# A new order of the attention steps on all engines, and the first expert table ahead of the late weight groups

**Trace summary.** The page is one execution under the profiler, slowest core; times in us unless marked ns, Lnnn a source line. Parts: engine busy times, 40 slices in busy tenths (PEclk is TensorE's granted clock), DMA queues, the critical chain, the costliest instruction groups (busy, mean ns, idle before and its releaser), DMA issues. The chain is left out here.

```text
span 394.4 us, 6321 instructions
## 1 busy us (share of the span) xinstructions
PE 325.8 (83%) x1642; PEld 252.8 (64%) x1643; DVE 236.0 (60%) x686; ACT 137.5 (35%) x264; POOL 132.4 (34%) x149
## 2 busy tenths in 40 slices
PE   3977988798959899759908896988999999729997
PEld 3545566666747578558706585766787877628775
DVE  3176558576596366994593657754455556336673
ACT  3344554556433634621403143212322322202221
POOL 4230236325273143826300752572322332300000
PEclk9999898889995989965957999999999999959999
DMA  5790030300003031311101442474333334076971
GB/s 174 227 348 2 2 91 18 106 2 0 2 0 106 0 122 41 106 57 57 54 14 41 137 161 83 148 240 162 126 113 118 111 108 138 14 256 235 285 221 67
DMA packets 28815, 42.31 MB, mean 107 GB/s; under 512 B 3499, under 2 KB 23415, under 8 KB 28792
## 3 DMA queue, kind: packets, MB, share of 16 engines
q1 hardware_dynamic: 19712, 25.29, 21.1%
q0 software_dynamic: 4656, 12.66, 8.5%
q10 hardware_dynamic: 4424, 4.08, 3.0%
HBM read 26.21 MB, written 17.65 MB: 111 GB/s over the span
## 5 line engine op out<-in xcount | busy, mean ns | idle before, releaser
L1515 PE MATMUL ps<-w_parts,xs_hi 128*128 x312 | 97.2, 411 | 8.2 <-DVE xs_lo L1109 8.0
L1515 PEld LDWEIGHTS ps<-w_parts,xs_hi 128*128 128x128 f32 x312 | 54.8, 190 | 21.8 <-issue 13.4
L509 POOL TENSOR_TENSOR w_parts<-w_copy,w_parts 128x512 fp32r<-128x512 f32 x24 | 32.4, 1348 | 86.3 <-ACT w_copy L634 86.3
L1515 PE MATMUL ps<-w_parts,xs_lo 128*128 x156 | 48.9, 395 | 0.0
L721 ACT ACTIVATE xs_hi<-ps 128x256 fp32r<-128x256 f32 x39 | 14.9, 383 | 96.8 <-PE ps L1505 88.5
L823 DVE TENSOR_REDUCE row_max<-ps 128x8 f32<-128x512 f32 x32 | 22.0, 686 | 43.1 <-PE ps L1347 40.0
L517 POOL DMA_INDIRECT routed_x<-xm,place_id x32 | 32.8, 1024 | 19.4 <-DVE place_id L928 10.2
L1109 DVE TENSOR_TENSOR xs_lo<-ps,xs_hi 128x256 fp32r<-128x256 f32 x39 | 16.5, 424 | 37.9 <-ACT xs_hi L721 37.9
L554 POOL DMA_INDIRECT routed_g<-k_wide,return_id x20 | 19.4, 972 | 53.7 <-DVE return_id L1127 52.5
L1374 PEld LDWEIGHTS ps<-v_blk,probs_t 128*128 128x128 f32 x256 | 35.0, 219 | 1.1 <-issue 1.1
L1374 PE MATMUL ps<-v_blk,probs_t 128*128 128x34 f32 x256 | 35.0, 297 | 0.3 <-ACT probs_t L651 0.3
(11 more groups left out here) (206 smaller groups left out, 555.1 us busy)
## 6 DMA issues: line engine op xcount, KB each, us to landing
w_rows<-routed_g SPq DMA_DIRECT2D x16, 512.0 KB, 4.7
w_rows<-in_L_ffn_W SPq DMA_DIRECT2D x7, 1024.0 KB, 5.3
bo_wide<-routed_x SPq DMA_DIRECT2D x20, 130.0 KB, 2.0
v_blk<-routed_x SPq DMA_DIRECT2D x19, 130.0 KB, 2.1
x_all<-in_x SPq DMA_DIRECT2D x4, 512.0 KB, 7.7
out<-qo_t ACTq DMA_DIRECT2D x16, 128.0 KB, 3.7
routed_x<-w_rows ACTq DMA_DIRECT2D x8, 130.0 KB
setup_rows<-in_L_ffn_W SPq DMA_DIRECT2D x1, 1024.0 KB, 5.4
```

Source lines behind the costliest of these rows:

```text
L509: nc.gpsimd.tensor_tensor(w1_lo[:, e, m, cols], w1_copy[:, k % 2], w1_hi[:, e, m, cols].bitcast(F32), ALU.subtract).then_inc(w1_lo_ready, 1)
L1515: last = nc.tensor.matmul(bank, xpart[:, s, d], wpart[:, bass.ds(e, 1), d, w].rearrange("p o n -> p (o n)"), start=(k == 0 and d == 0), st ...
```

**Timings so far.**

| | before |
|---|---|
| median of 3 runs | 393.96 us (391.39 to 397.31) |
| the profiled execution's own time | 396.17 us |
| its span | 394.4 us |
| mean granted TensorE clock (1.00 is full speed) | 0.913 |
| TensorE busy (matmul) | 325.8 us, 83% |
| VectorE busy | 236.0 us, 60% |
| ScalarE busy | 137.5 us, 35% |
| GpSimd busy | 132.4 us, 34% |

**Task.**

```python
xn = layernorm(x)
Q = xn @ Wq.T + bq;  K = ctx @ Wk.T + bk;  V = ctx @ Wv.T + bv      # 16 heads
scores = where(tril, Q K^T / sqrt(16), -inf)                        # 1024 x 64 per head
x = x + tanh(g0) * ((softmax(scores) @ V) @ Wo.T + bo)
y = layernorm(x)
top2, ids = top_k(softmax(y @ Wg.T), 2);  top2 /= sum(top2) + 1e-9
for e in range(8):                                                  # b1: 1024, W1[e]: 1024 x 256
    a, b = split(y @ W1[e].T + b1[e], 2)
    out += ((a * sigmoid(b)) @ ffn_Wo.T + ffn_bo) * weight_of(e)
x = x + tanh(g1) * out
```

**Modification.** Each engine's queue in an attention step is put in a new order. VectorE weighs tile t in step t (before: tile t-1, between the two shifts of step t); residual half 0 of a chunk stands in its step 3 and half 1 in step 0 of the next chunk (before: steps 0 and 1). The moments of chunks 2 and 3 move from steps (0, 3) and (1, 3) to (0, 3) and (1, 1), behind the weighing. The weight groups get three places in a step (head, middle, end) instead of two; the users of bank 5 (head inputs, queries, weight groups) are spread, and TensorE's score product stands behind them. ScalarE's second exponential stands behind the output of the attention rows. Behind the steps, the first table stands ahead of all late weight groups, and `route(2)` moves from the end of this queue into expert tile 0; places, norms, logits and later tables of the expert stage move by up to two tiles. The turned rows of the FFN input of chunks 0 to 2 go into the space of `wk_t` and `wv_t` and no longer into `x_head`, which the turned rows of the attention input keep for themselves.

The diff, shortened (unchanged parts and the moved waits of the helpers of TensorE in part left out):

```diff
-W1_FIRST = {...}
-W1_SECOND = {...}
-FOLDS = {(0, 0): 0, (0, 2): 1, (1, 0): 2, (1, 2): 3, (2, 0): 4, (2, 3): 5, (3, 2): 6, (3, 3): 7}
+W1_HEAD = {(0, 3): 3, (1, 3): 11, (3, 1): 21}
+W1_MIDDLE = {(0, 1): 0, (0, 2): 2, (0, 3): 4, (1, 0): 6, (1, 1): 8, (1, 2): 10, (1, 3): 12, (2, 0): 13, (2, 1): 15, (2, 2): 17,
+             (2, 3): 18, (3, 0): 19, (3, 1): 22}
+W1_END = {(0, 1): 1, (0, 3): 5, (1, 0): 7, (1, 1): 9, (2, 0): 14, (2, 1): 16, (3, 0): 20, (3, 1): 23}
+FOLDS = {(0, 0): 0, (0, 1): 1, (0, 2): 2, (1, 2): 3, (1, 3): 4, (2, 3): 5, (3, 2): 6, (3, 3): 7}
...
-RANKS_2, HEADS_3, ROUTER_3, RANKS_3 = 0, 3, 4, 8
-PLACES_2, MOMENTS_3, NORM_3, LOGITS_3, TOP_3, ROUTE_3, PLACES_3 = 0, 1, 2, 5, 6, 7, 8
-TABLE_2, TABLE_3 = (3, 4, 5), (9, 10, 11)
+RANKS_2, HEADS_3, ROUTER_3, RANKS_3 = 1, 3, 4, 7
+ROUTE_2, PLACES_2, MOMENTS_3, NORM_3, LOGITS_3, TOP_3, ROUTE_3, PLACES_3 = 0, 1, 2, 3, 5, 5, 6, 7
+TABLE_2, TABLE_3 = (3, 4, 5), (8, 9, 10)
...
@@ VectorE, in step (c, i)
                 if t + 1 < TILES:
                     shift(2 * t + 2)
-                if t > 0:
-                    weigh(t - 1)
-                if i == 0 and alive(c - 1):
-                    residual(c - 1, 0)
-                    if alive(c - 2):
-                        shift_logits(c - 2)
-                if i == 1 and alive(c - 1):
-                    residual(c - 1, 1)
-                if i == 3 and alive(c - 2):
-                    read_ranks(c - 2)
-                    places(c - 2)
+                if i == 0 and alive(c - 2):
+                    shift_logits(c - 2)
                 if t + 1 < TILES:
                     shift(2 * t + 3)
...
-                if i == 3 and alive(c + 2):
-                    moments(c + 2)
+                if i == 1 and alive(c - 1):
+                    moments(CHUNKS + c - 1)
+                if i == 2 and alive(c - 1):
+                    ffn_norm(c - 1)
+                if i == 3 and alive(c - 2):
+                    read_ranks(c - 2)
+                    places(c - 2)
+                weigh(t)
+                if i == 0 and alive(c - 1):
+                    residual(c - 1, 1)
+                    dve.wait_ge(res_ready, c * 2)
+                if i == 3:
+                    residual(c, 0)
+                if i == 1 and alive(c - 2):
+                    route(c - 2)
+                if (c, i) == (0, 3):
+                    moments(2)
+                if (c, i) == (1, 1):
+                    moments(3)
...
@@ VectorE, behind the steps
-            weigh(TILES - 1)
-            residual(3, 0)
+            for part in range(3):
+                table(0, part)
             late_rests(0)
             shift_logits(2)
+            late_rests(1)
             residual(3, 1)
-            late_rests(1)
             route_top(2)
             late_rests(2)
             late_rests(3)
-            for part in range(3):
-                table(0, part)
-            route(2)
...
@@ TensorE, in step (c, i)
                 turn_probs(t)
+                if i == 1 and alive(c + 1):
+                    head_input(c + 1, 0)
+                if i == 3 and alive(c - 1):
+                    ffn_input(c - 1, 1)
+                if i == 3 and alive(c - 2):
+                    ranks(c - 2)
+                if (c, i) in W1_HEAD:
+                    early_w1(W1_HEAD[c, i], c, i)
                 if t + 1 < TILES:
                     scores(2 * t + 3)
-                if i == 1 and alive(c + 1):
-                    head_input(c + 1, 0)
                 if i == 2 and alive(c + 1):
                     queries(c + 1, 0)
-                if i == 3 and alive(c - 1):
-                    ffn_input(c - 1, 1)
+                if i == 1 and (c, i) in W1_MIDDLE:
+                    early_w1(W1_MIDDLE[c, i], c, i)
                 if t > 0:
                     turn_attn(t - 1)
-                if (c, i) in W1_FIRST:
-                    early_w1(W1_FIRST[c, i], c, i)
                 weigh(t)
+                if i == 1 and alive(c + 1):
+                    head_input(c + 1, 1)
+                if i != 1 and (c, i) in W1_MIDDLE:
+                    early_w1(W1_MIDDLE[c, i], c, i)
...
                 if i == 3:
                     project(c, 0)
-                if (c, i) in W1_SECOND:
-                    early_w1(W1_SECOND[c, i], c, i)
+                if i == 0 and (c, i) in W1_END:
+                    early_w1(W1_END[c, i], c, i)
                 if t + 2 < TILES:
                     scores(2 * t + 4)
-                if i == 2 and alive(c - 2):
-                    ranks(c - 2)
+                if i == 2 and alive(c + 1):
+                    queries(c + 1, 1)
+                if i != 0 and (c, i) in W1_END:
+                    early_w1(W1_END[c, i], c, i)
```

More of the change, by code:

```diff
@@ L50 @@
 FOLD_STEPS = 2
-SCATTER_AFTER = {0: (2, 0, 2), 1: (2, 2, 4), 2: (2, 4, 6), 3: (2, 6, 8),
-                 8: (3, 0, 2), 9: (3, 2, 4), 10: (3, 4, 6), 11: (3, 6, 8)}
-RANKS_2, HEADS_3, ROUTER_3, RANKS_3 = 0, 3, 4, 8
-PLACES_2, MOMENTS_3, NORM_3, LOGITS_3, TOP_3, ROUTE_3, PLACES_3 = 0, 1, 2, 5, 6, 7, 8
-TABLE_2, TABLE_3 = (3, 4, 5), (9, 10, 11)
-PADS_AFTER = 11
+SCATTER_AFTER = {1: (2, 0, 2), 2: (2, 2, 4), 3: (2, 4, 6), 4: (2, 6, 8),
+                 7: (3, 0, 2), 8: (3, 2, 4), 9: (3, 4, 6), 10: (3, 6, 8)}
+RANKS_2, HEADS_3, ROUTER_3, RANKS_3 = 1, 3, 4, 7
+ROUTE_2, PLACES_2, MOMENTS_3, NORM_3, LOGITS_3, TOP_3, ROUTE_3, PLACES_3 = 0, 1, 2, 3, 5, 5, 6, 7
+TABLE_2, TABLE_3 = (3, 4, 5), (8, 9, 10)
+PADS_AFTER = 9
 ALL_GROUPS = EXPERTS * GROUPS
@@ L130, in gated_attention_moe_kernel @@
         k_blk2 = sb_first("k_blk2", [P, KD, HALF_HEADS * KEYS])
-        wk_t = sb_first("wk_t", [P, KD, D])[:]
-        wv_t = sb_first("wv_t", [P, KD, D])[:]
+        wkv_t = sb_first("wkv_t", [P, 2, KD * D])
+        wk_t, wv_t = (wkv_t[:, n].rearrange("p (m d) -> p m d", m=KD) for n in range(2))
         reused.close()
@@ L151, in gated_attention_moe_kernel @@
         x_tail = attn_t[:, 0]
-        x_rows = [x_head[:], x_head[:], x_head[:], x_tail]
+        x_rows = [wkv_t[:], wkv_t[:], wkv_t[:], x_tail]
         w1_rows_all = sb("w1_rows", [P, 2, MT, D])
@@ L530, in _ @@
             for c, i in STEPS:
-                if (c, i) in W1_FIRST:
-                    w1_rest(W1_FIRST[c, i])
+                if (c, i) in W1_HEAD:
+                    w1_rest(W1_HEAD[c, i])
+                if (c, i) in W1_MIDDLE:
+                    w1_rest(W1_MIDDLE[c, i])
                 if (c, i) in ((0, 3), (1, 2), (2, 0), (3, 1)):
@@ L536, in _ @@
                     power(CHUNKS + c - 1)
+                if (c, i) == (1, 1):
+                    power(3)
                 if (c, i) in ((2, 3), (3, 0)):
@@ L540, in _ @@
                     scatter(1, 0, 8)
-                if (c, i) in W1_SECOND:
-                    w1_rest(W1_SECOND[c, i])
-                if i == 3 and 2 <= c + 2 < CHUNKS:
-                    power(c + 2)
+                if (c, i) in W1_END:
+                    w1_rest(W1_END[c, i])
+                if (c, i) == (0, 3):
+                    power(2)
             pool.wait_ge(w1_turned, ALL_GROUPS)
@@ L689, in _ @@
                 if t + 1 < TILES:
-                    exps(2 * t + 3)
+                    exps(2 * t + 2)
+                if (c, i) in W1_HEAD:
+                    w1_part(W1_HEAD[c, i], 5)
+                if i == 1 and (c, i) in W1_MIDDLE:
+                    w1_part(W1_MIDDLE[c, i], 5)
+                if i == 2 and alive(c + 1):
+                    queries(c + 1, 0)
                 if i == 0 and alive(c - 2):
@@ L694, in _ @@
                     attn_out(t - 1)
-                if (c, i) in W1_FIRST:
-                    w1_part(W1_FIRST[c, i], 5)
+                if t + 1 < TILES:
+                    exps(2 * t + 3)
+                if i != 1 and (c, i) in W1_MIDDLE:
+                    w1_part(W1_MIDDLE[c, i], 5)
                 if i == 1 and alive(c + 1):
                     head_input(c + 1, 1)
+                if i == 2 and alive(c - 1):
+                    ffn_input(c - 1, 0)
                 if i == 2 and alive(c + 1):
                     queries(c + 1, 1)
[L701 to L704, removed]
+                if (c, i) in W1_END:
+                    w1_part(W1_END[c, i], 5)
             def late_parts(n):
@@ L1137, in _ @@
                 gated(i, i % SLOTS4, i // SLOTS4 if i >= SLOTS4 else None)
+                if i == ROUTE_2:
+                    route(2)
                 if i == MOMENTS_3:
@@ L1239, in head_input @@
                 elif c > 1 and m == 0:
-                    pe.wait_ge(w1_copied, W1_SECOND[c - 1, 0] + 1)
-                elif c > 1:
-                    pe.wait_ge(w1_copied, W1_FIRST[c - 1, 1] + 1)
+                    pe.wait_ge(w1_copied, W1_END[c - 1, 0] + 1)
+                elif c > 0:
+                    pe.wait_ge(w1_copied, W1_MIDDLE[c - 1, 1] + 1)
                 elif m > 0:
@@ L1298, in early_w1 @@
             def early_w1(k, c, i):
-                half = 1 if k == W1_FIRST.get((c, i)) else KD
```

(26 more changed lines are left out.)

8 lines of the change are left out of this document (removed).

**After the run.** Change in run time: -6.1%.

| | before | after |
|---|---|---|
| median | 395.47 us (391.39 to 397.31, 4 runs) | 370.64 us (369.17 to 377.58, 4 runs) |
| ratio | | 0.939, 95% interval 0.927 to 0.951 |
| profiled execution's own time, span | 396.17 us, 394.4 us | 369.51 us, 367.8 us |
| mean granted TensorE clock | 0.913 | 0.940 |

A forecast was written before the change was run, and what follows sets the result against it. The prediction took TensorE with short stops to bound the attention steps. From 393.96 us it subtracted 7.5 us there and 3.5 us at the seam, giving 383 us, between 375 and 392.

The forecast's parts named there:

- the larger term: Attention steps: 9 us of TensorE's 17.1 us of stops removed, 1.5 us given back, 7.5 us net.
- VectorE weighs tile t-1 late, and the change cures that: Attention steps: late weighing and residuals make TensorE's two 7.0 us waits before transposing attention rows; new order finishes both in time.
- The 3.1 us behind bank 5 may shrink: Attention steps: spacing transposes into bank 5 may shrink TensorE's 3.1 us wait behind L638, counted within the 17.1 us.
- Its granted clock I leave as it is: TensorE's work stays the same; its granted clock, 0.83 and 0.79 in the later stretches, was forecast without change.
- At the seam 3.5 us: Seam to the experts: earlier first table and deferred routing shrink 3.7 us before the first xs_lo to almost nothing; 3.5 us gained.
- the rest of that queue is the same work: Seam: beyond the moved table and routing, VectorE's queue was taken as unchanged, so only 3.5 us was counted.
- The expert and mixing stages are unchanged: After the seam: no time change in the expert and mixing stages; deferred routing fits in VectorE's slack there.
- VectorE, now last in each step, holds the others: about 402 us: Attention steps: late shifts cost TensorE 1.2 us in all 16, 19 us lost against 11 won; slower by over 2%: chance 0.05.

**Why the prediction was wrong.**

It forecast 383 us (375 to 392), from 7.5 us in the attention steps and 3.5 us at the seam, with the granted clock and the later stages left as they were. The kernel takes 370.6 us. The direction was right; the size was missed by half, and the mechanism it named for the larger term was not the one at work.

**The main cause of the measured outcome** is the order of the attention steps, which take 127.0 us and no longer 153.0 (26.0 of the 26.6 us between the two traces). It has two halves that each bring time without the other. The new queues of TensorE and ScalarE, with VectorE's queue of the steps as it was, gave 376.4 us against 393.4 us; by its trace 16.6 us of that lie in the steps, and the new seam and expert stage were in it too. About half of this is the work between two users of PSUM bank 5: with the users put side by side again in two of the four steps of a chunk, and nothing else changed but what makes them adjacent, the kernel took 380.0 us against 370.6 us. What the other places of score products and exponentials bring was not taken apart. VectorE's new queue alone, on the old queues of the others, gave 383.1 us against 393.4 us (10.3 us), and 5.7 us where the others are new as well (376.4 against 370.6 us).

**"VectorE weighs tile t-1 late, and the change cures that": this step failed.** With the weighing in its own step, and residuals and routing moved with it, but the folds left, the kernel took 404.6 us against 395.1 us, slower. With the weighing and residuals put back in the kernel after, it took 370.7 us against 370.6 us. The waits of TensorE for the weighing and the residual were real (14.0 us), but the name in a wait is only the last link. Behind the stop of 4.02 us stood a fold of 2.27 us and a copy held to 2.22 us. In VectorE's half of the gain it is the places of folds, moments and routing that are left as the cause. The runs narrow this down: the kernel that took 404.6 us and the one with VectorE's whole new queue, 383.1 us, differ only in the places of three folds and of the moments of chunk 3. Which of these it is stays open. Moving the one fold ahead of tile 9 took its stop from 4.02 to 0.71 us and left the kernel at 394.3 us.

**"The 3.1 us behind bank 5 may shrink": mis-sized.** The wait list of TensorE's matmuls showed 3.1 us for the drain of the queries, and another 2.1 us for that of the head inputs, which the forecast did not count. Spacing is worth about 9 us, by the kernel with its users put side by side again (380.0 against 370.6 us). In its steps nine pairs waited 0.56 to 0.69 us each, 5.8 us in all, where 0.7 us was left with the pairs spaced; in one step with the same 47 matmuls at full clock that made 1.14 us. The rest came beside these waits: in its trace the steps were 8.2 us longer, of which 4.1 us are matmuls at a clock of 0.93 and no longer 0.95, and the seam was 3.4 us longer.

**"Its granted clock I leave as it is": this step failed, and is half of what the steps gained.** Of the 26.0 us that the attention steps lost, 13.1 are idle time of TensorE and 12.9 are faster matmuls; the granted clock of the stretch rose from 0.88 to 0.95, that is, less of it at 1.2 GHz and more at 2.4. So the idle time was mis-sized (7.5 us net forecast, 13.1 measured), and as much again came on top. The traces of before had the warning: 0.83 and 0.79 in two stretches with stops, 1.00 from 280 to 315 us, where TensorE had none. What the runs show of the coupling is not a simple rule, and the clock does not follow the sum of the idle time:

- With the new queues of TensorE and ScalarE alone, TensorE's idle time in the steps fell from 23.7 to 10.2 us, as low as in the kernel after, and the clock stayed at 0.88. With VectorE's new queue alone the idle time stayed at 20.9 us and the clock rose to 0.94. So the first half brought the idle time and the second the clock. Each figure is of one execution, and that of the first kernel was the slowest of its four (378.4 us, clock 0.91 over the whole span, where the others had 0.93 to 0.94).
- Transposes put into three stops made the kernel faster (391.4 against 395.1 us) though it did more work, but by 3.6 us where 8 to 14 were expected.
- Taking one stop away left the clock of the steps at 0.89 and the time as it was. In that run no stop before tile 14 was above 1.84 us, and several stretches still ran at half clock. Part of this is not of the edit: the steps ahead of it differ from those of before in their clock too (0.64 against 0.84 in tile 1, 1.00 against 0.83 in tile 4).

The Trainium skill, in "TensorE: Matmul & The Clock Gate", section "A second HAM failure mode: psum-queue depth-cycling", says that small idle pieces between groups of matmuls can make the clock swing between its two levels. A step of the run without the one stop agrees, at 0.64 with stops of 1.84 and 0.69 us; but in the kernel with the users of bank 5 side by side, a step with two stops of 0.69 us ran at 1.00. What raised the clock in the kernel after stays open.

**"At the seam 3.5 us": right for the part it named, mis-sized for the whole.** With the first table and the routing put back behind the late weight groups, the kernel took 374.2 us against 370.6 us, 3.55 us. The seam as a whole became 6.8 us shorter, 5.9 us of it idle time of TensorE; "the rest of that queue is the same work" left out the other half. With VectorE's new queue of the steps alone and the old seam, the seam was already 1.6 us shorter; the remainder is not taken apart.

**"The expert and mixing stages are unchanged": missed for the expert tiles.** They took 151.3 us and no longer 145.2, with the same idle time and a clock of 0.92 where it had been 0.96; 6.1 us of the gain were given back there. No run isolates why, but the traces narrow it down. The five kernels that keep the old queues of TensorE and the old expert stage took 144.9 to 147.0 us, whichever queue VectorE had in the steps; the five with the new ones took 150.4 to 153.2 us, whether or not the table and the routing of chunk 2 were put back. The mixing stage kept its 40 us. The sum of the trace is -26.0 - 6.8 + 6.1 + 0.1 = -26.6 us, from a span of 394.4 us to 367.8 us.

**"VectorE, now last in each step, holds the others: about 402 us": near in number for that part alone, not in cause.** With the weighing in its own step and the folds left it was 404.6 us, but not by 1.2 us in each of 16 steps: the steps as a whole became 1.6 us longer, and most of the loss lies behind them. TensorE's longest stop in its steps, 4.73 us, stood behind a fold of 3.14 us.

**What to carry to other kernels.**

Where several engines pass work through one PSUM bank, put other work between two writes to it. Here 1.87 us of other matmuls between them left no wait for the drain, 1.0 us left 0.36 us, and an adjacent pair cost 0.56 to 0.69 us. Before a wait is put down to the operation it names, read what that engine's queue did ahead of it, and undo that part alone to see what it is worth. Where the granted clock of a stretch is below 1.00 and TensorE has stops there, widen the range of the forecast for the clock: here it was as large as the idle time removed, though one edit removed the idle time without it, and taking away a single stop brought none of it.

**What was not expected of the hardware.**

- VectorE and GpSimd held each other: a copy of 8 columns took 2.22 us where it takes 0.17 us, and GpSimd's addition of 2.36 us took 4.48 us, when both worked on data in SBUF. In the kernel after, GpSimd's operations of 137.9 to 144.0 us held an addition of 4 elements a row for 5.14 us (0.17 us otherwise). The weighing stood behind it, and TensorE's stop of 1.97 us at 144.65 us waited for that weighing; from 145 to 152 us the granted clock was 0.50. The Trainium skill, in "SBUF — State Buffer", section "SBUF: two separate sides", says that the two engines share a pair of ports by an exclusive lock: some kinds of VectorE operation and GpSimd's take it for the whole instruction, and the one that comes later blocks. The trace agrees, with the end of the copy (114.77 us) at the end of GpSimd's addition (114.74 us).
- Half clock moves about. Taking away a stop that stood ahead of 10.2 us at half clock left the total of half clock in the steps as it was, at other places, some of them ahead of the edit.
